# Two short reorderings in a gated cross-attention kernel: ScalarE's copy of maxima ahead of two steps' queries, and two late projections moved to another PSUM bank

## The chip, the cores and the metric

The kernel runs on one core of one Trainium2 chip. The metric is the device time of one execution in microseconds (us); three executions of the kernel before gave a median of 221.14 us (220.16 to 226.08). In what follows PE is TensorE's matmul, PEld its weight load, ACT is ScalarE, DVE is VectorE, POOL is GpSimd, and SP is SyncE, which here only issues DMAs.

## The reference, cut to what matters

32 batches; each has 128 queries of 128 features (`x`) and a context of 77 rows (`ctx_1024`), used both as keys and as values. Attention has 16 heads of 8 features; a feed-forward part with ternary weights follows.

```python
q = _layernorm(x)                                   # queries; keys and values are ctx, unprojected
energy = einsum('nqhd,nkhd->nhqk', q, k)            # 16 heads of 8
attn = softmax(where(mask == 0, -1e20, energy) / sqrt(128), axis=3)
out = einsum('nhql,nlhd->nqhd', attn, v).reshape(N, q_len, 128) @ w_out.T + b_out
x = x + tanh(g_xattn) * out
h = _bitlinear(n, w_fc) + gate * (n @ v.T @ fast_b.T @ u.T)      # n = _layernorm(x)
x = x + tanh(g_ffn) * _bitlinear(relu(h) ** 2, w_proj)
```

## The kernel before, in words

Every engine has its program written out by hand, as a loop over steps 0 to 34, with semaphores between the engines; nothing is scheduled by a tool, so each engine works its rows off in the written order. A step handles one batch in several stages at once: step i takes the scores of batch i, the transposed scores and the exponentials of batch i - 1 (`EXP_LATE`), the product with the values of batch i - 2 (`VALUES_LATE`) and the projection of batch i - 3 (`PROJECT_LATE`). So `LAST_STEP` is 34, and steps 32 to 34 only drain the stages.

One step of PE (line 1107), in order: the scores of group 0 (L1055, in the first four batches L1050 and L1052); the transpose of the maxima of batch i - 1 (L1112); the transposed scores of batch i - 1 (L1066, L1071); the matmuls that subtract the maximum from them (L1080), which wait for ACT's copy of the transposed maxima, `nmaxT` (L638); the scores of groups 2, 1 and 3; the projection of batch i - 3 (L1130); in some steps the transposes of four batches' keys (L984) or queries (L994); the values of batch i - 2 (L1095) and the softmax denominators (L1103).

One step of ACT (line 609): the exponentials of batch i - 1 (L573, two halves); small weight work in some steps; the transposed queries (L537, L542); the normalized queries `q` of the batches that `q_of(i)` lists (L564), which wait for POOL's `shift` (L437); the expanded keys (L548); and the copy `nmaxT` of batch i (L638), which waits for PE's transpose in step i + 1. Step 2 also copies `woT` and `fbT` (L578, L579). Since ACT's copy of batch 2 stands in its step 2, PE's step 3 waits for everything ahead of it there.

One step of DVE (line 814): four maxima over the scores (L774), statistics, the addition of a projection to `X` (L837, semaphore `s_x1`), then `rden`, the reciprocal of the denominators (L843), and the scaling to `on` (L846), which the projection reads. POOL adds thirds of the probabilities for the denominators (L444), spreads the values over the heads (`vx`, L457), adds the bias (L466) and makes `rstd` and `shift` of four batches at a time.

From batch 4 on the scores read `KM` and `QM`, two tiles filled by DMAs that SP issues (L357 for keys, L365 for queries); the first scores of each fourth batch wait for all of them. For batches 4 to 7 these are issued after a long list of loads of `CV` on the same queue, and ahead of 12 more.

PSUM has eight banks: `pST` (four, the transposed scores), `pS` (two, the scores), `pAV` (values and denominators) and `pT` (scores of group 2, transposes). `proj(i)` says where a projection goes: up to step 31 into the tail of `pS[0]`, from step 32 on into columns 256 to 383 of `pAV`. From step 32 on the values, which write the same bank, wait until DVE has read the projection (L1091, L1092). Steps 31 to 34 are also interleaved with the feed-forward part of the first group of four batches: its transposes (L1164 into `pS[0]`), `hidden` (L1171, in pieces after steps 32 and 33 and at the end). After them come the transposes of the second group into `pT`, `project` (L1179) into `pAV`, and a loop over the groups.

Of the kernel before, what the change touches and what calls it, by code (L numbers as in the profile page):

```python
# [4 lines left out]
B, SQ, SK, D = 32, 128, 77, 128  # L5
# [11 lines left out]
BANK = 512  # L17
# [25 lines left out]

STATS_AHEAD, Q_AHEAD, BIAS_AHEAD = 12, 7, 3
EARLY_STATS = {0: (8, 9), 1: (10, 11), 2: (12, 13, 14)}
EARLY_Q = {0: (4, 5, 6), 1: (7,), 2: (8, 9)}

# [12 lines left out]
EXP_LATE, VALUES_LATE, PROJECT_LATE = 1, 2, 3  # L62
LAST_STEP = B - 1 + PROJECT_LATE
# [4 lines left out]
def flamingo_kernel(nc, x, ctx_in, mask, g_xattn, g_ffn, w_out, b_out, fast_b, w_fc, w_proj, u, v, gate,  # L68
# [5 lines left out]
    with ctx:  # L74
# [3 lines left out]
        def pb(name, banks=1):  # L78
            return ctx.enter_context(nc.psum_tensor(name, [128, banks * BANK], f32))

        def sem(name):
            return ctx.enter_context(nc.semaphore(name))
# [85 lines left out]
        pS = [pb(f"pS{n}") for n in range(2)]  # L168
        pAV = pb("pAV")
        pT = pb("pT")  # L170
        st = pST[:].rearrange("p (g c) -> p g c", c=BANK)

        def proj(i):
            return pS[0][:, BANK - SQ:BANK] if i < B else pAV[:, 2 * SQ:3 * SQ]

        pMaxima = [pS[0], pS[1], pT, pS[0]]
        pMaxT = pS[1][:, BANK - SQ // 2:].bitcast(bf16)
# [80 lines left out]
        s_x1 = sem("s_x1")  # L258
# [20 lines left out]
        def wait(eng, semaphore, value):  # L279

            if not isinstance(value, int) or value > 0:
                eng.wait_ge(semaphore, value)
# [4 lines left out]
        def batch(b):  # L287
            return 0 <= b < B
# [4 lines left out]
        def q_of(i):  # L293
            return [b for b in EARLY_Q.get(i, (i + Q_AHEAD,)) if b < B]

# [4 lines left out]
        def keys_of(i):  # L300

            return (i + TG) // TG if i % TG == 0 and (i + TG) // TG < NG else None

        def queries_of(i):

            return (i + 3) // TG if i % TG == 1 and (i + 3) // TG < NG else None

        def queries_late(i):

            return queries_of(i) is not None and i == 1  # L310
# [209 lines left out]
        def _(act):  # L520
# [11 lines left out]
            def transposed_queries(n, bank=pT[:]):  # L532

                act.wait_ge(s_TQ, n + 1)
                wait(act, s_own_q, 16 * GROUPS * (n - 2))
                wait(act, s_S, GROUPS * TG * (n - 1))
                nc.scalar.activation(QTb[n % 2][:].rearrange("p t q -> p (t q)"), bank, ACT.Copy  # L537
                                     ).then_inc(s_QTb, 1)
                wait(act, s_ST, HALVES * TG * (n - 1))
                if n == 0:  # L540
                    nc.scalar.activation(KXb[0][:, GK:], KX[0][:, GK:], ACT.Copy).then_inc(s_KXb, 1)
                nc.scalar.activation(QT[n % 2][:].rearrange("p t q -> p (t q)"), bank, ACT.Copy).then_inc(s_QT, 1)  # L542
# [10 lines left out]
            def rounded_keys(n):  # L553

                act.wait_ge(s_KX, n + 1)
                wait(act, s_own_k, 16 * GROUPS * (n - 2))
                wait(act, s_S, GROUPS * TG * (n - 1))
                nc.scalar.activation(KXb[n % 2][:], KX[n % 2][:], ACT.Copy).then_inc(s_KXb, 1)

            def queries(b):  # L560
                at = b % RING
                act.wait_ge(s_shift, b // TG + 1)
                wait(act, s_TQ, b // TG)
                nc.scalar.activation(q[:, b % TG], X[:, b], ACT.Identity, bias=shift[:, at:at + 1],  # L564
                                     scale=rstd_ok[:, at:at + 1]).then_inc(s_qn, 1)

            def exponentials(b, h):

                pair = slice(h * GROUPS // HALVES, (h + 1) * GROUPS // HALVES)
                act.wait_ge(s_ST, HALVES * b + h + 1)  # L570
                if h == 0:
                    wait(act, s_av, b - 1)
                nc.scalar.activation(PT[b % 2][:, pair].rearrange("r g j q -> r g (j q)"),  # L573
                                     st[0:JR, pair, 0:NJ * SQ], ACT.Exp, scale=float(D) ** -0.5).then_inc(s_exp, 1)

            def w_out_and_fast():
                act.wait_ge(s_small_pe, 1)
                nc.scalar.activation(woT[:], pT[:, 0:D], ACT.Copy)  # L578
                nc.scalar.activation(fbT[:], pT[0:RANK, D:D + RANK], ACT.Copy).then_inc(s_small_ev, 1)  # L579

            def u_weights():
                act.wait_ge(s_small_pe, 2)
                nc.scalar.activation(uT[:], pT[0:RANK, :], ACT.Copy).then_inc(s_small_ev, 1)

            def fast_product():
                act.wait_ge(s_small_pe, 3)
                nc.scalar.activation(bv[:], pT[0:RANK, 0:D], ACT.Copy).then_inc(s_small_ev, 1)

            def low_rank():
                act.wait_ge(s_small_pe, 4)  # L590
                nc.scalar.activation(lowrank[:], pT[:], ACT.Copy, scale=gains[:, 2:3]).then_inc(s_small_ev, 1)

            def scale_fc():
                act.wait_ge(s_rounded, 1)
                for n in range(HB):
                    cols = slice(HID + n * D, HID + (n + 1) * D)
                    last = nc.scalar.activation(tern[:, cols], tern[:, cols], ACT.Copy, scale=scale[:, n:n + 1])
                last.then_inc(s_ternary, 1)

            def scale_proj():  # L600
                act.wait_ge(s_rounded, 2)
                nc.scalar.activation(tern[:, 0:HID], tern[:, 0:HID], ACT.Copy, scale=scale[:, HB:]
                                     ).then_inc(s_ternary, 1)

            def w_proj():
                act.wait_ge(s_wT_pe, 2)
                nc.scalar.activation(w2T[:].rearrange("p t e -> p (t e)"), pT[:], ACT.Copy).then_inc(s_w2T, 1)

            def step(i):
                if i > 0 and keys_of(i - 1) is not None:  # L610
                    rounded_keys(keys_of(i - 1))
                if batch(i - EXP_LATE):
                    exponentials(i - EXP_LATE, 0)
                    exponentials(i - EXP_LATE, 1)
                if i == SMALL_STEPS[0]:
                    w_out_and_fast()
                if i == SMALL_STEPS[1]:
                    u_weights()
                if i == SMALL_STEPS[2]:
                    fast_product()  # L620
                if i == SMALL_STEPS[3]:
                    low_rank()
                if i == SCALE_FC:
                    scale_fc()
                if i == SCALE_PROJ:
                    scale_proj()
                if i == TURN_PROJ:
                    w_proj()
                if queries_of(i) is not None and not queries_late(i):
                    transposed_queries(queries_of(i))  # L630
                for b in q_of(i):
                    queries(b)
                if keys_of(i) is not None:
                    expanded_keys(keys_of(i))
                if batch(i):
                    act.wait_ge(s_maxT, i + 1)
                    wait(act, s_ST, HALVES * (i - 1))
                    nc.scalar.activation(nmaxT[i % 2][:], pMaxT, ACT.Copy).then_inc(s_nmaxT, 1)  # L638
                if queries_late(i):
                    transposed_queries(queries_of(i))  # L640

# [21 lines left out]
            for i in range(LAST_STEP + 1):  # L663
                step(i)
                if i == B - 1:
                    normalized(0, pS[0][:])
# [289 lines left out]
        def _(pe):  # L956
# [129 lines left out]
            def values(b):  # L1086

                pe.wait_ge(s_vx, b + 1)
                pe.wait_ge(s_exp, HALVES * (b + 1))
                wait(pe, s_on, b)  # L1090
                if b + VALUES_LATE >= B:  # L1091
                    pe.wait_ge(s_x1, b)  # L1092
                for j in range(NJ):
                    for g in range(GROUPS):
                        nc.tensor.matmul(pAV[g * GD:(g + 1) * GD, 0:SQ], vx[b % 2][:, j, g], PT[b % 2][:, g, j],  # L1095
                                         start=(j == 0), stop=(j == NJ - 1))
# [63 lines left out]
            def group_transposes(n, bank):  # L1160
                pe.wait_ge(s_xn, n + 1)
                wait(pe, s_xnT, n)
                for t in range(TG):
                    last = nc.tensor.transpose(bank[:, t * SQ:(t + 1) * SQ], xn[:, t], ident[:])  # L1164
                last.then_inc(s_fT, 1)
# [49 lines left out]
                    hidden(0, range(2, 3))  # L1215
            hidden(0, range(3, HB))
            pe.wait_ge(s_w2T, 1)
            group_transposes(1, pT[:])
            pe.wait_ge(s_x1, B)
            project(0)  # L1220
# [52 lines left out]
```

## Time and profile before

| | |
|---|---|
| median of 3 executions | 221.14 us (220.16 to 226.08) |
| the profiled execution's own time | 220.38 us |
| its span, first to last instruction | 218.2 us, so 2.2 us lie around it |
| mean granted clock of PE | 0.991 of full speed |
| PE busy | 201.6 us, 92% of the span |
| DVE, POOL, ACT busy | 170.4, 130.3, 125.6 us |

A profile row gives a start within the span and a duration in us, or a group with its count; what stands in brackets is the engine's idle time just before the row and who ended it. The granted clock is that of PE, as a share of full speed (1.00 is 2.4 GHz, 0.50 is 1.2 GHz).

### The profile page before, as it was taken

What the parts mean: (1) busy time and instruction counts of PE and PEld (TensorE: products, weight loads), DVE (VectorE), ACT (ScalarE), POOL (GpSimd) and SP (SyncE); (2) the same over time, 40 slices, a digit from 0 to 9 for tenths busy, and PEclk for the clock granted to TensorE, in tenths of its full rate; (3) what the DMA queues carried; (4) which work ended last, traced back from release to release, by engine and by line L of the source; (5) the groups of instructions that cost most, each with busy time, mean ns of one, the idle gap of its engine ahead of it and who ended that gap; (6) DMA issues with size and microseconds to landing.
All of it is one profiled execution on the core that took longest, in us unless ns stands there. A gap on an engine that the chain in (4) does not pass through costs nothing.

```text
span 218.2 us, 7956 instructions
## 1 busy us (share of the span) xinstructions
PE 201.6 (92%) x3008; PEld 138.6 (63%) x3008; DVE 170.4 (78%) x494; ACT 125.6 (58%) x237; POOL 130.3 (60%) x207
## 2 busy tenths in 40 slices
PE   7978889899899998988999999899899999999994
PEld 2334557576576656665766766667486687668764
DVE  4799648888898889699798989995679667876652
ACT  1787347867857857946976955455225324522540
POOL 7695798679769758899989895848210111011000
PEclk9999979999999999999999999999999999999999
DMA  6986936451247446220120120000001101110111
GB/s 165 182 161 117 255 102 146 110 159 30 63 117 141 118 99 124 70 53 0 31 57 3 25 66 3 3 3 3 0 2 53 48 0 48 48 48 0 48 48 48
DMA packets 25313, 15.25 MB, mean 70 GB/s; under 512 B 3135, under 2 KB 23712, under 8 KB 25280
## 3 DMA queue, kind: packets, MB, share of 16 engines
q1 hardware_dynamic: 23520, 14.32, 27.8%
q8 instruction: 22, 0.36, 0.7%
q10 hardware_dynamic: 1152, 0.25, 0.6%
q0 software_dynamic: 608, 0.23, 0.6%
q14 instruction: 11, 0.09, 0.1%
HBM read 9.54 MB, written 2.10 MB: 53 GB/s over the span
## 4 chain that ended last, share of the span: by engine, by line
PE 67%; DVE 17%; issue 5%; DMA 5%; POOL 3%; ACT 1%; DVEq 0%; ACTq 0%; POOLq 0%
PE pAV L1179 12%; PE pAV L1095 11%; DVE rden L843 7%; PE pAV L1103 6%; PE pST L1171 6%; PE pS L1055 6%; PE pS L1171 6%; PE pST L1071 4%; DVE nmax L774 4%; DMA headv<-in_headv_dram 3%; PE pS L1130 3%; PE pST L1066 2%; PE pT L1055 2%; PE pT L994 2%; PE pST L1080 2%
## 5 line engine op out<-in xcount | busy, mean ns | idle before, releaser
L444 POOL TENSOR_TENSOR PT<-PT 104x256 f32<-104x256 f32 x64 | 46.8, 731 | 22.1 <-ACT PT L573 21.8
L573 ACT ACTIVATE PT<-pST 104x768 f32<-104x768 f32 x64 | 48.4, 810 | 17.8 <-PE pST L1080 17.8
L843 DVE RECIPROCAL rden<-pAV 128x128 f32<-128x128 f32 x32 | 30.6, 956 | 18.9 <-PE pAV L1103 18.8
L774 DVE TENSOR_REDUCE nmax<-pS 128x4 bf16<-128x312 f32 x96 | 43.9, 467 | 0.3 <-PE pS L1130 0.3
L457 POOL TENSOR_TENSOR vx<-CV,headv 104x384 f32<-104x384 f32 x32 | 32.5, 1017 | 3.1 <-issue 3.1
L1055 PE MATMUL pS<-KM,QM 128*128 128x312 bf16 x84 | 24.9, 304 | 6.5 <-DVE nmax L774 6.4
L517 POOL TENSOR_TENSOR frstd<-fveps,minus_half 128x4 f32<-128x4 f32 x6 | 6.0, 1008 | 40.6 <-DVE fveps L791 40.6
L1095 PE MATMUL pAV<-PT,vx 104*32 104x128 f32 x768 | 28.2, 281 | 1.6 <-POOL vx L457 0.6
L1179 PE MATMUL pAV<-w2T,r 128*128 128x128 f32 x240 | 28.3, 275 | 0.0
L1179 PEld LDWEIGHTS pAV<-w2T,r 128*128 128x128 f32 x240 | 27.6, 192 | 0.5 <-issue 0.5
L650 ACT ACTIVATE r<-pS 128x512 f32<-128x512 f32 x16 | 9.6, 597 | 30.4 <-PE pS L1171 30.4
L1071 PE MATMUL pST<-QT,KX 32*104 32x128 f32 x768 | 26.5, 268 | 0.0
L1071 PEld LDWEIGHTS pST<-QT,KX 32*104 32x104 f32 x768 | 25.0, 166 | 0.0
L857 DVE TENSOR_TENSOR r<-r 128x512 f32<-128x512 f32 x32 | 21.9, 690 | 3.3 <-ACT r L650 2.5
L1095 PEld LDWEIGHTS pAV<-PT,vx 104*32 104x32 f32 x768 | 19.5, 111 | 5.8 <-issue 2.4
L1055 PEld LDWEIGHTS pS<-KM,QM 128*128 128x128 bf16 x84 | 8.1, 97 | 20.4 <-DVE nmax L774 14.5
L1103 PE MATMUL pAV<-PT,headv 104*32 104x128 f32 x512 | 20.4, 277 | 0.0
L774 DVE TENSOR_REDUCE nmax<-pT 128x4 bf16<-128x312 f32 x32 | 15.1, 470 | 3.1 <-PE pT L1052 1.8
L638 ACT ACTIVATE nmaxT<-pS 128x128 bf16<-128x128 bf16 x32 | 9.0, 281 | 14.6 <-PE pS L1112 14.6
L564 ACT ACTIVATE q<-X,shift,rstd_ok 128x128 f32<-128x128 f32 x32 | 15.3, 494 | 2.3 <-POOL shift L437 2.3
L1171 PE MATMUL pST<-xnT,w1T 128*128 128x512 f32 x32 | 15.3, 595 | 0.0
L1171 PE MATMUL pS<-xnT,w1T 128*128 128x512 f32 x32 | 15.2, 596 | 0.0
(157 smaller groups left out, 346.4 us busy)
## 6 DMA issues: line engine op xcount, KB each, us to landing
CV<-in_ctx_dram SPq DMA_DIRECT2D x24, 104.0 KB
KM<-KXb SPq DMA_DIRECT2D x28, 78.0 KB, 2.4
out_dram<-X SPq DMA_DIRECT2D x7, 256.0 KB, 2.3
CV<-in_ctx_dram SPq DMA_DIRECT2D x12, 100.0 KB
QM<-QTb SPq DMA_DIRECT2D x28, 32.0 KB, 1.9
CV<-in_ctx_dram SPq DMA_DIRECT2D x16, 52.0 KB
C<-in_ctx_dram SPq DMA_DIRECT2D x1, 616.0 KB
X<-in_x_dram SPq DMA_DIRECT2D x2, 256.0 KB, 3.7
```

Of the source, the lines that this page charges most:

```text
L444: nc.gpsimd.tensor_tensor(PT2[b % 2][:, pair], PT[b % 2][:, pair, 0], PT[b % 2][:, pair, 1], ALU.add).then_inc(s_PT2, 1)
L457: nc.gpsimd.tensor_tensor(vx[b % 2][:], CV[:, b].rearrange("r j (g c) -> r j g c", c=GD), headv[:].unsqueeze(1).unsqueeze(1).broadcast_to( ...
L573: nc.scalar.activation(PT[b % 2][:, pair].rearrange("r g j q -> r g (j q)"), st[0:JR, pair, 0:NJ * SQ], ACT.Exp, scale=float(D) ** -0.5).t ...
L774: nc.vector.tensor_reduce(nmax[b % 2][:, g, 0:GH], pMaxima[g][:, 0:GK].rearrange("p (j v k) -> p v j k", j=NJ, k=KJ), AX.XY, ALU.max, nega ...
L843: nc.vector.reciprocal(rden[:], pAV[:, SQ:2 * SQ]).then_inc(s_rden, 1)
L857: nc.vector.tensor_tensor(r2[:, j], r[:, j], r[:, j], ALU.mult).then_inc(s_sq, 1)
L1055: nc.tensor.matmul(place[:, 0:GK], QM[p][g][:, t], KM[p][g][:, t], start=True, stop=True).then_inc(s_S, 1)
L1071: nc.tensor.matmul(st[0:JR, g, j * SQ:(j + 1) * SQ], KX[p][rows, block_:block_ + JR], QT[p][rows, t], start=False, stop=False, skip_group_ ...
L1095: nc.tensor.matmul(pAV[g * GD:(g + 1) * GD, 0:SQ], vx[b % 2][:, j, g], PT[b % 2][:, g, j], start=(j == 0), stop=(j == NJ - 1))
L1103: last = nc.tensor.matmul(pAV[g * GD:(g + 1) * GD, SQ:2 * SQ], headv[:], probs[:, g], start=first, stop=not first)
L1171: nc.tensor.matmul(pH[j], w1T[:, j * 128:(j + 1) * 128], xnT[:], start=True, stop=True).then_inc(s_H, 1)
L1179: last = nc.tensor.matmul(bank[:, t * D:(t + 1) * D], r2[:, j, t * SQ:(t + 1) * SQ], w2T[:, j], start=(j == 0 and t == tiles_[0]), stop=(j ...
```

## The change

Four places. In step 2 the query of batch 9 is taken out and put into step 3, ahead of that of batch 10 (`EARLY_Q`). In steps 2 and 3, and only there, ACT's queries come after the copy `nmaxT` and no longer ahead of it. The projections of batches 29 and 30 (steps 32, 33) go to the last 128 columns of `pT` and no longer to `pAV`; that of batch 31 stays in `pAV`. With this the values of batches 30 and 31 no longer wait for `s_x1`, and the transposes of the second group, which write `pT`, wait for `s_x1` of batch 30.

```diff
-EARLY_Q = {0: (4, 5, 6), 1: (7,), 2: (8, 9)}
+EARLY_Q = {0: (4, 5, 6), 1: (7,), 2: (8,), 3: (9, 10)}
...
         def proj(i):
-            return pS[0][:, BANK - SQ:BANK] if i < B else pAV[:, 2 * SQ:3 * SQ]
+            if i < B:
+                return pS[0][:, BANK - SQ:BANK]
+            return pT[:, BANK - SQ:BANK] if i < LAST_STEP else pAV[:, 2 * SQ:3 * SQ]
...
-                for b in q_of(i):
+                for b in q_of(i) if i not in (2, 3) else ():
                     queries(b)
...
                     nc.scalar.activation(nmaxT[i % 2][:], pMaxT, ACT.Copy).then_inc(s_nmaxT, 1)
+                for b in q_of(i) if i in (2, 3) else ():
+                    queries(b)
...
                 wait(pe, s_on, b)
-                if b + VALUES_LATE >= B:
-                    pe.wait_ge(s_x1, b)
                 for j in range(NJ):
...
             pe.wait_ge(s_w2T, 1)
+            pe.wait_ge(s_x1, B - 1)
             group_transposes(1, pT[:])
```

On ACT, from the exponentials of step 2 to those of step 4 (line numbers of the changed kernel are up to 5 higher). Before:

```order
L573 ACTIVATE PT<-pST 104x768 [waits s_ST] x2
L578 ACTIVATE woT<-pT 128x128 [waits s_small_pe]
L579 ACTIVATE fbT<-pT 16x16
L564 ACTIVATE q<-X,shift,rstd_ok 128x128 [waits s_TQ,s_shift] x2
L638 ACTIVATE nmaxT<-pS 128x128 [waits s_ST,s_maxT]
L573 ACTIVATE PT<-pST 104x768 [waits s_av,s_ST]
L573 ACTIVATE PT<-pST 104x768 [waits s_ST]
L564 ACTIVATE q<-X,shift,rstd_ok 128x128 [waits s_TQ,s_shift]
L638 ACTIVATE nmaxT<-pS 128x128 [waits s_ST,s_maxT]
L573 ACTIVATE PT<-pST 104x768 [waits s_av,s_ST]
```

On ACT with the change, the same stretch:

```order
L576 ACTIVATE PT<-pST 104x768 [waits s_ST] x2
L581 ACTIVATE woT<-pT 128x128 [waits s_small_pe]
L582 ACTIVATE fbT<-pT 16x16
L641 ACTIVATE nmaxT<-pS 128x128 [waits s_ST,s_maxT]
L567 ACTIVATE q<-X,shift,rstd_ok 128x128 [waits s_TQ,s_shift]
L576 ACTIVATE PT<-pST 104x768 [waits s_av,s_ST]
L576 ACTIVATE PT<-pST 104x768 [waits s_ST]
L641 ACTIVATE nmaxT<-pS 128x128 [waits s_ST,s_maxT]
L567 ACTIVATE q<-X,shift,rstd_ok 128x128 [waits s_TQ,s_shift] x2
L576 ACTIVATE PT<-pST 104x768 [waits s_av,s_ST]
```

The first `nmaxT` has moved from behind two queries to ahead of one, and the second from behind one query to ahead of two.

On PE, steps 32 to 34, from the projection of batch 29 on. Before:

```order
L1130 MATMUL pAV<-woT,on 128x128 [waits s_x1,s_on]
L1095 MATMUL pAV<-PT0,vx0 32x128 [waits s_on,s_x1,s_exp,s_vx]
...
L1171 MATMUL pS1<-xnT,w1T 128x512 [waits s_xnT,s_nmaxT]
L1171 MATMUL pS0<-xnT,w1T 128x512
L1130 MATMUL pAV<-woT,on 128x128 [waits s_x1,s_on]
L1095 MATMUL pAV<-PT1,vx1 32x128 [waits s_on,s_x1,s_exp,s_vx]
...
L1130 MATMUL pAV<-woT,on 128x128 [waits s_x1,s_on]
L1171 MATMUL pST<-xnT,w1T 128x512 [waits s_xnT]
L1164 MATMUL pT<-ident,xn 128x128 [waits s_xnT,s_xn,s_w2T]
```

On PE with the change, the same rows:

```order
L1133 MATMUL pT<-woT,on 128x128 [waits s_x1,s_on]
L1098 MATMUL pAV<-PT0,vx0 32x128 [waits s_on,s_exp,s_vx]
...
L1174 MATMUL pS1<-xnT,w1T 128x512 [waits s_xnT,s_nmaxT]
L1174 MATMUL pS0<-xnT,w1T 128x512
L1133 MATMUL pT<-woT,on 128x128 [waits s_x1,s_on]
L1098 MATMUL pAV<-PT1,vx1 32x128 [waits s_on,s_exp,s_vx]
...
L1133 MATMUL pAV<-woT,on 128x128 [waits s_x1,s_on]
L1174 MATMUL pST<-xnT,w1T 128x512 [waits s_xnT]
L1167 MATMUL pT<-ident,xn 128x128 [waits s_xn,s_xnT,s_x1,s_w2T]
```

No row has moved; two projections have another bank, two rows have lost the wait for `s_x1`, and the last one has got it.

## Rows read from the trace of the kernel before

**Rows 1.** The page: PE's granted clock in 40 slices; chain by engine; a group of POOL.
```profile
PEclk9999979999999999999999999999999999999999
...
PE 67%; DVE 17%; issue 5%; DMA 5%; POOL 3%; ACT 1%; DVEq 0%; ACTq 0%; POOLq 0%
...
L444 POOL TENSOR_TENSOR PT<-PT 104x256 f32<-104x256 f32 x64 | 46.8, 731 | 22.1 <-ACT PT L573 21.8
```
**Rows 2.** The chain in order of time, around step 3: start, duration, what.
```profile
27.80 0.17 ACT nmaxT L638
...
28.02 0.37 PE pST L1080 x4
```
**Rows 3.** Timeline of ACT, steps 2 to 4: start, duration, [idle before <-releaser].
```profile
26.93 0.88 ACT L564 ACTIVATE q<-X,shift,rstd_ok 128x128 f32<-128x128 f32 x2 [1.10 <-POOL shift L437]
27.71 0.26 ACT L638 ACTIVATE nmaxT<-pS 128x128 bf16<-128x128 bf16 x1
...
33.04 0.28 ACT L638 ACTIVATE nmaxT<-pS 128x128 bf16<-128x128 bf16 x1 [2.73 <-PE pS L1112]
34.42 1.51 ACT L573 ACTIVATE PT<-pST 104x768 f32<-104x768 f32 x2 [1.10 <-PE pST L1080]
```
**Rows 4.** Timeline of PE, steps 3 and 4.
```profile
25.86 0.23 PE L1112 MATMUL pS<-identb,nmax 128*128 128x128 bf16 x1
...
26.22 0.82 PE L1071 MATMUL pST<-QT,KX 32*104 32x128 f32 x24
28.02 0.37 PE L1080 MATMUL pST<-nmaxT,selmax 32*104 32x384 bf16 x4 [0.97 <-ACT nmaxT L638]
...
30.16 1.51 PE L1095 MATMUL pAV<-PT,vx 104*32 104x128 f32 x24
...
32.46 0.44 PE L1055 MATMUL pS<-KM,QM 128*128 128x312 bf16 x1
...
35.74 0.86 PE L1095 MATMUL pAV<-PT,vx 104*32 104x128 f32 x24
```
**Rows 5.** DMAs of L365: the last one for batches 4 to 7; all 28.
```profile
L365 SPq DMA_DIRECT2D QM<-QTb x1: 597/597/597, 28.1 to 28.1; - x1
...
DMA to landing us min/median/max: 3.1/3.1/3.1
...
DMA to landing us min/median/max: 1.8/1.9/3.5
```
**Rows 6.** A stretch: busy PE, PEld, DVE, ACT, POOL, then PE's clock, DMA share, GB/s.
```profile
30.08:33.50 3.42, 3.42 (x52) 2.46 (x54) 1.59 (x3) 0.51 (x2) 3.34 (x6) 0.50 0.45 127
```
**Rows 7.** Timeline of PE, step 8, which has key transposes as step 4 has.
```profile
49.01 0.31 PE L1055 MATMUL pS<-KM,QM 128*128 128x312 bf16 x1
...
51.87 0.54 PE L1095 MATMUL pAV<-PT,vx 104*32 104x128 f32 x12
```
**Rows 8.** Timeline of POOL: denominators' sums of batch 1; last of batch 31.
```profile
28.72 0.73 POOL L444 TENSOR_TENSOR PT<-PT 104x256 f32<-104x256 f32 x1
...
153.35 0.72 POOL L444 TENSOR_TENSOR PT<-PT 104x256 f32<-104x256 f32 x1
```
**Rows 9.** Timeline of PE, steps 32 and 33.
```profile
150.69 0.49 PE L1130 MATMUL pAV<-woT,on 128*128 128x128 f32 x2
151.66 0.86 PE L1095 MATMUL pAV<-PT,vx 104*32 104x128 f32 x24 [0.47 <-ACT PT L573]
...
...
154.71 0.38 PE L1130 MATMUL pAV<-woT,on 128*128 128x128 f32 x2
155.67 0.86 PE L1095 MATMUL pAV<-PT,vx 104*32 104x128 f32 x24 [0.58 <-DVE X L837]
```
**Rows 10.** Timeline of DVE, steps 32 and 33.
```profile
151.22 0.29 DVE L837 TENSOR_TENSOR X<-pAV,X 128x128 f32<-128x128 f32 x1 [0.86 <-PE pAV L1130]
...
154.00 0.29 DVE L846 TENSOR_TENSOR on<-pAV,rden 128x128 f32<-128x128 f32 x1
...
155.24 0.28 DVE L837 TENSOR_TENSOR X<-pAV,X 128x128 f32<-128x128 f32 x1
```

## The prediction, made before the changed kernel was run

> **What bounds the kernel now.** I read the chain that ended last first, by engine and then in order of time: PE holds two thirds of it, DVE 17%, ACT 1% [rows 1]. So PE's idle time, and what holds PE's rows back, is what counts. Then I went to the two places of the change in the chain, and from there to the timelines of PE, ACT and DVE, to see which wait ends last. POOL is not a bound in the steps between: its largest group stood idle 22.1 us waiting for ACT's exponentials [rows 1], so it follows when the others come earlier.
>
> Place one is step 3. The chain goes through ACT's copy of the maxima into PE's subtraction [rows 2], ahead of which PE was idle 0.97 us [rows 4]. ACT had the transposed maxima from 26.09 on (25.86 + 0.23) [rows 4], but its queue stood 1.10 us for POOL's shift and then made two queries, and the copy began only at 27.71 [rows 3]. Behind this gap PE's granted clock fell to 0.50, that is 1.2 GHz, from 30.08 to 33.50 [rows 6]; it is the one dent that the page's row of the clock shows [rows 1].
>
> Place two is steps 32 and 33. Ahead of the values PE was idle 0.47 us and 0.58 us [rows 9]. The first is put down to ACT's exponentials in the row, but what came last is DVE's addition of the projection, which ran from 151.22 to 151.51 [rows 10] just ahead of the 151.66. The second is DVE's addition of 155.24 to 155.52, which had stood behind other DVE work [rows 10].
>
> **Step 3: the copy.** ACT is free at 25.83 (26.93 less the 1.10 idle) [rows 3] and the maxima are there at 26.09, so the copy can be done by about 26.4 and PE's subtraction starts when its transposed scores end, at 27.04 (26.22 + 0.82) [rows 4]: 0.97 us earlier. The values of step 3 then start at 29.19 in place of 30.16. They and the denominators took 2.30 us at half clock (30.16 to 32.46) [rows 4, 6], so 1.15 at full. The denominators wait for POOL's sum, which ends at 29.45 (28.72 + 0.73) [rows 8]; that is ahead of their turn. PE would be ready for step 4 at 29.19 + 1.15 = 30.34, 2.1 us before its 32.46.
>
> But something else is late next: the first scores of step 4 wait for the DMAs that fill QM. The last of them is issued at 28.1 and lands 3.1 us later [rows 5], at 31.2. SP's queue waits for nothing that the change moves, so this time stays. I take 31.3 as the start of step 4, a gain of 32.46 - 31.3 = 1.16 us, with a new idle gap of about 0.9 us on PE.
>
> Here a rule can be weighed. The last QM took 3.1 us to land where the median of the 28 is 1.9 [rows 5]; with 1.9 it would land at 30.0, PE would be ready later than that, and the gain at step 4 would be 32.46 - 30.34 = 2.12 in place of 1.16. I take the row, and keep 2.12 as the upper end. The Trainium skill, "DMA: Bandwidth & Descriptors", section "Issuing engines are not separate DMA queues", says that transfers from all issuing engines run on the same 16 DMA engines and interleave; by it the loads issued right behind the last QM slow it in the changed kernel too, and the sum stays at 1.16.
>
> **Step 4: the clock.** From its first scores to its values step 4 took 35.74 - 32.46 = 3.28 us [rows 4], part of it at half clock. Step 8 does the same work with key transposes at full clock in 51.87 - 49.01 = 2.86 us [rows 7]. If the fall does not come in the changed kernel, 0.42 us more is gained, and the early part comes to 1.16 + 0.42 = 1.58 us.
>
> **The queries that moved.** Two queries (0.88 us for two [rows 3]) now stand in step 3 behind the copy that waits for PE's step 4. Before, ACT was idle 1.10 us between that copy and the next exponentials [rows 3]; two queries fill 0.88 of it. So they cost nothing, with 0.22 us to spare; without that cover they would cost up to 0.88. The query of batch 8 starts, as before, when POOL's shift is there, at 26.93, and ends by 27.4 [rows 3], while PE's subtraction of 27.04 to 27.41 still runs. POOL and PE read the queries of batches 9 and 10 a step or more later.
>
> **Steps 32 and 33.** The values no longer wait for DVE's addition. What they still wait for is done: `on`, which the projection ahead of them needed too, the exponentials, and POOL's last sum, which ends at 154.07 (153.35 + 0.72) [rows 8]. So they follow the projection at once: 0.47 us in step 32 and 0.58 us in step 33 [rows 9], together 1.05. Does step 33 keep the first 0.47? Its projection waits for `on`, which ends at 154.29 [rows 10] and moves with the values, and for PE's hidden block between, which moves too. DVE's second addition is then off the path, and it is over long before the end of step 34, where the new wait of the second group's transposes asks for it: 155.52 [rows 10] at the latest, and PE gets there only after the values of 155.67 [rows 9], their denominators, two hidden blocks and a projection. That wait costs nothing; if DVE were that late, the whole 0.58 would be lost again. The reading and writing of `pT` for `pAV` has the same shapes and I cost it at nothing. The lower bound of this part is 0 (were DVE's reciprocal and scaling, which end at 154.29 [rows 10], the true limit of both steps), the upper one 1.05.
>
> **The sum.** 1.58 + 1.05 = 2.63 us against the profiled execution's own 220.38 us: 217.75, and I say 217.7 us. The median shown is 0.76 us above the profiled execution and the lowest 0.22 below, and the range has to cover that.
>
> **Rivals.**
> - *The clock falls all the same.* If the low stretch stays at 30.08 to 33.50, step 4 from 31.3 gets 2.2 us of half clock, 1.1 us of work, where before it got 1.04 us of it (32.46 to 33.50), 0.52 of work: the early gain is 0.58, the total 1.63, and the time 218.8 us. If it only moves behind the new 0.9 us gap, into steps that before ran at 1.00, a stretch as long as the old (3.42 us [rows 6]) costs 1.71 us: the early part is 1.58 - 1.71 = -0.13, the total 0.92, and the time 219.5. For it speaks that the new gap is nearly as long as the old one; against it, that the new one has the values and denominators of step 3 close ahead of it, where the old one had the transposed scores ahead and scores behind. [...]
> - *The DMA lands earlier*, or PE gets through step 3 with the gain of 2.12: 2.12 + 0.42 + 1.05 = 3.59, 216.8 us. Against it speaks that nothing of the change touches SP's queue.
> - *Only one place pays.* If the late part gives nothing, 220.38 - 1.58 = 218.8. If the early part gives nothing (the DMA at step 4 lands as late as 32.4, as PE's first scores began then), 219.3.
> - *Slower than before.* The new gap at step 4, followed by DVE's waits in steps 4 and 5, lets the clock fall for several stretches. Each us at 0.50 costs 0.5 us, so it takes over 2.63 / 0.5 = 5.3 us beyond the old low stretch, which the forecast had removed, to end above 220.38; two stretches like the old and a half of one (8.5 us) would give 217.75 + 4.3 = 222.0. Against it: in the whole trace of before the clock fell once [rows 1], and the gaps of 0.47 and 0.58 us in steps 32 and 33 [rows 9] did not do it.
>
> **How the numbers follow.** Forecast (217.7, within half a us): 0.50. Clock falls all the same (218.8 to 219.5): 0.26. DMA earlier (216.8): 0.08. Only one place pays (218.8 to 219.3): 0.10. Slower than before: 0.04. Nothing of the two (220.4): 0.02. The range of 216.4 to 219.8 takes in the first four with the spread of the runs and leaves out about 0.13. A change of 2%, about what a measurement of this kernel can tell from none, is 4.4 us of 221.14: 216.7 or less for faster. That takes the larger part of the third case or a low run of the first: 0.08. Slower by 2% needs over 225.5, about 15 us of half clock: 0.02. Within 2%: 0.90.
>
> **What would show it.** In the changed profile: ACT's copy near 26.1 and ahead of the query; PE's subtraction near 27.0 without idle time ahead of it; an idle gap of about 0.9 us ahead of the first scores of step 4, ended by a DMA, with these near 31.3; a granted clock of 1.00 from 26 to 36; the exponentials of step 4 not behind queries; the values of step 4 near 34.1; the values of steps 32 and 33 right behind their projections. I am wrong if PE starts step 4 at another time than the landing, if the clock row shows 0.50 anywhere behind step 2, if DVE's reciprocal takes over the waits of steps 32 and 33, or if POOL or ACT in steps 5 to 31 stretch a step so that the early gain is smaller in step 31 than in step 5.

## The result, and the profile after

The changed kernel took 219.28 us (median of 22 runs, 217.92 to 224.82), the kernel before 220.59 us (22 runs, 218.71 to 226.78). The ratio is 0.9957, with a 95% interval of 0.9937 to 0.9976: about 0.95 us faster (0.0043 of 220), where 2.7 us were forecast. The time lies inside the range, but the gain is a third of the one worked out. The ratio leaves out the slow runs, those over 1.5% above the fastest of their kernel, and the profiled execution of the changed kernel (223.43 us, PE's clock at 0.50 from 14 to 34 us) is one of them, so the lines below are of a second profiled execution of the same kernel (218.39 us; the run `e3_whole_again` below), whose clock was 1.00 throughout.

The page: the granted clock, the chain by engine, and the POOL group of [rows 1].

```profile
PEclk9999999999999999999999999999999999999999
...
PE 69%; DVE 17%; DMA 5%; issue 5%; POOL 2%; ACT 1%; DVEq 0%; ACTq 0%; POOLq 0%
...
L447 POOL TENSOR_TENSOR PT<-PT 104x256 f32<-104x256 f32 x64 | 47.0, 735 | 20.7 <-ACT PT L576 20.3
```

The timeline of ACT in steps 2 to 4, which answers to [rows 3]:

```profile
26.66 0.28 ACT L641 ACTIVATE nmaxT<-pS 128x128 bf16<-128x128 bf16 x1 [0.30 <-PE pS L1115]
27.46 0.49 ACT L567 ACTIVATE q<-X,shift,rstd_ok 128x128 f32<-128x128 f32 x1 [0.53 <-POOL shift L440]
...
32.22 0.28 ACT L641 ACTIVATE nmaxT<-pS 128x128 bf16<-128x128 bf16 x1 [2.87 <-PE pS L1115]
32.40 0.87 ACT L567 ACTIVATE q<-X,shift,rstd_ok 128x128 f32<-128x128 f32 x2
33.34 1.51 ACT L576 ACTIVATE PT<-pST 104x768 f32<-104x768 f32 x2
```

The copy no longer stands behind POOL's shift, and two queries fill the place in front of the exponentials without any idle time behind them, as forecast. The timeline of PE in steps 3 and 4, which answers to [rows 4]:

```profile
26.76 0.82 PE L1076 MATMUL pST<-QT,KX 32*104 32x128 f32 x24
27.41 0.33 PE L1085 MATMUL pST<-nmaxT,selmax 32*104 32x384 bf16 x4
...
29.51 0.86 PE L1098 MATMUL pAV<-PT,vx 104*32 104x128 f32 x24
31.82 0.31 PE L1060 MATMUL pS<-KM,QM 128*128 128x312 bf16 x1 [1.02 <-DMA QM<-QTb]
...
34.81 0.86 PE L1098 MATMUL pAV<-PT,vx 104*32 104x128 f32 x24
```

PE's wait of 0.97 us for the copy [rows 4] is gone, and 1.02 us now stand ahead of step 4, ended by the DMA. That DMA, the last one of L368 for batches 4 to 7, answers to [rows 5]:

```profile
L368 SPq DMA_DIRECT2D QM<-QTb x1: 590/590/590, 28.6 to 28.6; - x1
...
DMA to landing us min/median/max: 3.2/3.2/3.2
```

In steps 32 and 33, which answer to [rows 9], both projections go to `pT` and the values follow at once:

```profile
149.86 0.49 PE L1133 MATMUL pT<-woT,on 128*128 128x128 f32 x2
150.27 0.86 PE L1098 MATMUL pAV<-PT,vx 104*32 104x128 f32 x24
...
153.32 0.38 PE L1133 MATMUL pT<-woT,on 128*128 128x128 f32 x2
153.64 0.86 PE L1098 MATMUL pAV<-PT,vx 104*32 104x128 f32 x24
```

From the first of these projections to the second it is 153.32 - 149.86 = 3.46 us, before it was 154.71 - 150.69 = 4.02 [rows 9]. On paper, then, every row of the forecast is there, about half a us late since the values of step 2 are (24.30 and not 23.75): no copy wait, a wait of about 1 us for the DMA, a full clock, and both late waits gone. Still, two thirds of the gain are missing.

### The profile page after: what moved, and what is told of

Its sections match the earlier page's. It is cut to its first block, busy times and chain, and to the rows that moved or that the text cites. A ratio compares the mean times of both kernels' runs of the same rounds, so it can differ in the third digit from the quotient of the medians.

```text
span 221.3 us, 7954 instructions
## 1 busy us (share of the span) xinstructions
PE 206.6 (93%) x3007; PEld 141.3 (64%) x3008; DVE 170.5 (77%) x494; ACT 125.8 (57%) x237; POOL 129.7 (59%) x207
## 4 chain that ended last, share of the span: by engine, by line
PE 74%; DVE 15%; issue 4%; DMA 3%; SPq 2%; ACT 1%; DVEq 0%; ACTq 0%
PE pAV L1182 12%; PE pAV L1098 11%; DVE rden L848 7%; PE pAV L1106 6%; PE pS L1174 6%; PE pST L1174 6%; PE pST L1076 6%; PE pS L1060 5%; DVE nmax L779 4%; PE pS L1133 3%; DMA X<-in_x_dram 3%; PE pST L1071 2%; PE pT L999 2%; PE pST L1085 2%; PE pT L1060 2%
## 5 line engine op out<-in xcount | busy, mean ns | idle before, releaser
L1076 PE MATMUL pST<-QT,KX 32*104 32x128 f32 x768 | 28.3, 282 | 0.0
L1076 PEld LDWEIGHTS pST<-QT,KX 32*104 32x104 f32 x768 | 26.8, 177 | 0.1
```

What stands on the lines that cost most here:

```text
L1076: nc.tensor.matmul(st[0:JR, g, j * SQ:(j + 1) * SQ], KX[p][rows, block_:block_ + JR], QT[p][rows, t], start=False, stop=False, skip_group_ ...
```

## The experiments

Three theories for the first runs, in these names in the expectations. **A**: the clock decides; where it falls, the early half (ScalarE's order) gives nothing, and where it does not, the forecast's gain is there. **B**: the early half pays its 1.58 us, and it is the late half (the two projections) that gives little. **C**: the load of QM takes the whole early gain, whatever the clock.

**The two halves apart, and the whole once more.** The late half alone leaves ScalarE's program as before:

```diff
-            return pS[0][:, BANK - SQ:BANK] if i < B else pAV[:, 2 * SQ:3 * SQ]
+            if i < B:
+                return pS[0][:, BANK - SQ:BANK]
+            return pT[:, BANK - SQ:BANK] if i < LAST_STEP else pAV[:, 2 * SQ:3 * SQ]
...
-                if b + VALUES_LATE >= B:
-                    pe.wait_ge(s_x1, b)
...
+            pe.wait_ge(s_x1, B - 1)
```

> Only the late half of the change: the projections of batches 29 and 30 in the bank of the transposes, no wait for DVE's addition ahead of the values of steps 32 and 33; ScalarE's order is that of before. Theory A (the late half pays whatever the clock does, the early half is given back to the clock): 1.0 to 1.2 us faster than before, ratio about 0.995, and about as fast as the whole change. Theory B (the early half pays its 1.58 us, and the late half gives little): no more than 0.3 us faster, ratio 0.999 or more. In the profile both expect the values of steps 32 and 33 right behind their projections; B expects that the time comes back in step 34.

The early half alone has ScalarE's order and nothing else:

```diff
-EARLY_Q = {0: (4, 5, 6), 1: (7,), 2: (8, 9)}
+EARLY_Q = {0: (4, 5, 6), 1: (7,), 2: (8,), 3: (9, 10)}
...
-                for b in q_of(i):
+                for b in q_of(i) if i not in (2, 3) else ():
...
+                for b in q_of(i) if i in (2, 3) else ():
+                    queries(b)
```

> Only the early half: ScalarE's copy of the maxima ahead of the queries in steps 2 and 3, the query of batch 9 a step later; the projections as before. Theory A: within 0.4 us of before, ratio 0.998 to 1.002, because in most runs TensorE's clock is at half speed somewhere in the first 40 us in both kernels, and the 0.97 us of waiting that goes there comes back as work at half clock. Theory B: 1.4 to 1.7 us faster, ratio about 0.993. Theory C (the load of QM that step 4 waits for takes the whole gain, whatever the clock): within 0.4 us of before in runs without a fall of the clock too, with an idle gap ahead of the first scores of step 4 as long as the one that went.

The third is the changed kernel itself.

> The whole change once more, for a profile of an undisturbed run and for more times with their clocks. Theory A: 0.8 to 1.2 us faster than before; runs with a mean granted clock of 0.998 or more near 218.0 us, runs with 0.976 near 219.5 us, so that the clock of a run, not the order on ScalarE, says which time comes out. Theory C: the same times whatever the clock. In the profile A expects one or more stretches at half clock in the first 40 us.

The last two columns give the median, and the number, of the runs with like mean granted clock.

| | median, us | ratio to before (95%) | runs at a mean clock of 0.99 and more | runs at 0.975 to 0.977 |
|---|---|---|---|---|
| before | 220.54 | | 219.30 (11 runs) | 220.43 (8) |
| early half alone | 220.12 | 1.0008 (0.9981 to 1.0036) | 219.29 (4) | 220.25 (5) |
| late half alone | 218.67 | 0.9946 (0.9916 to 0.9976) | 218.25 (7) | 219.15 (2) |
| both | 218.84 | 0.9951 (0.9921 to 0.9981) | 218.14 (6) | 219.35 (4) |

The late half gives all of it, and the early half nothing, at a full clock as at a lower one. B falls with the ratios, A with the two right-hand columns: the clock is worth about 1 us (0.9 to 1.2 between the columns), but in all four kernels alike. That also goes against what C said of the third run, the same times whatever the clock. What C says of the load is left, and the late half's profile shows why, on PE in steps 3 and 4:

```profile
28.68 0.37 PE L1082 MATMUL pST<-nmaxT,selmax 32*104 32x384 bf16 x4 [0.97 <-ACT nmaxT L640]
30.82 0.86 PE L1095 MATMUL pAV<-PT,vx 104*32 104x128 f32 x24
32.64 0.31 PE L1057 MATMUL pS<-KM,QM 128*128 128x312 bf16 x1 [0.53 <-DMA QM<-QTb]
```

With ScalarE's old order, and a clock that is full here, PE waits for the copy (0.97 us) **and** then still for the DMA (0.53 us). The landing pins the start of step 4 in both kernels; taking the first wait away lengthens the second. The landing itself is not at one time: the last QM was issued at 29.3 here and landed 3.3 us later, with both halves at 28.6 and 3.2 us later.

**The landing taken away.** If the landing were the whole limit, earlier loads should set the early half's gain free. SP issues the next X, keys and queries ahead of the list of twelve loads:

```diff
             load_c(2)
-            load_pairs(1)
             load_x(3)
             own_keys(1)
             own_queries(1)
+            load_pairs(1)
             load_pairs(2)
```

Once in the kernel before, once in the changed one, and as a third run the changed kernel with the gap of step 4 filled by dummy matmuls, for what is left of A:

> The kernel before, with one list of loads on SyncE's queue put later: those of the value rows of batches 4 to 7 (12 DMAs) stand behind the filling of KM and QM for batches 4 to 7 and no longer ahead of it. Theory C (the first scores of step 4 wait for the last QM in most runs, with either order on ScalarE; it waited 0.53 us for it in a run with before's order and 1.02 us with the new one): QM lands near 27 us, the wait is gone, and about 0.5 us is gained on before, ratio 0.997 to 0.999. Theory A (the clock takes what the early half brings, the load does not matter): within 0.3 us of before. Both expect the 0.97 us of idle time ahead of the subtraction of step 3, since ScalarE's order is the old one.

> The whole change with the same list of loads put later. Theory C: the wait of about 1.0 us at step 4 is gone, and with it the copy ahead of the queries pays: 1.0 us faster than the whole change, 2.1 to 2.3 us faster than before, ratio 0.989 to 0.991; against the same loads with before's order on ScalarE and the old projections it is 1.7 us faster, 1.2 of them from the late half. Theory A: no faster than the whole change (ratio 0.995), since the clock takes it back.

```diff
+                if i == TG:
+                    pe.wait_ge(s_smax, GROUPS * TG)
+                    keep_busy(4, pT[:])
```

> The whole change, with four matmuls on zeros (0.21 us each at full clock) ahead of the first scores of step 4, where TensorE waits 1.02 us for QM; the loads stand as before. They do nothing for the result. Theory C: the same time as the whole change within 0.3 us, ratio 0.994 to 0.996: the matmuls lie in the wait and step 4 still starts when QM has landed. Theory A: fewer runs whose mean clock is 0.976 or 0.984, since the gap is filled, and so 0.3 to 0.8 us faster in the median than the whole change.

Before with the loads ahead: ratio 1.0024 (0.9984 to 1.0063). The whole change with them: 218.31 us, ratio 0.9941 (0.9913 to 0.9968), at best half a us better than the whole change. So C as I had put it, with 0.5 and 1.0 us to be gained, missed in both runs: the wait for the DMA is gone and next to nothing comes of it. PE's timeline of before with the loads ahead shows what is late next:

```profile
31.51 0.31 PE L1055 MATMUL pS<-KM,QM 128*128 128x312 bf16 x1
...
33.83 0.31 PE L1055 MATMUL pS<-KM,QM 128*128 128x312 bf16 x1 [0.46 <-DVE nmax L774]
...
38.59 0.31 PE L1055 MATMUL pS<-KM,QM 128*128 128x312 bf16 x1 [0.68 <-DVE nmax L774]
```

Step 4 starts without a wait, and inside steps 4 and 5 PE waits for DVE's maxima, which free the bank of the scores. In the whole change with the loads ahead PE waits for them in steps 3, 4 and 5, 0.65, 0.41 and 0.42 us.

The dummy matmuls, which first wait for DVE's maxima of batch 3, made it worse: 219.77 us, ratio 0.9988 (0.9959 to 1.0016), and of its 12 runs not one had a mean clock of 0.99 or more. In its profile the clock fell at 13 us, long before them, and PE came to them only at 32.19, when QM had landed (by 28.7 + 2.9 = 31.6): there was no gap to fill, and step 4 began 0.87 us later (33.06 - 32.19). So A's gain did not come, but what the dummies would do in a gap is not shown:

```profile
32.19 1.04 PE L966 MATMUL pT<-blank 128*128 128x512 bf16 x4
33.06 0.30 PE L1060 MATMUL pS<-KM,QM 128*128 128x312 bf16 x1
```

**DVE's fills.** What delays these maxima? At the end of steps 2 to 4 DVE copies the masks into KM and QM (two copies each), ahead of the maxima of the next step. DVE's timeline in the whole change, in steps 4 and 5:

```profile
36.17 0.96 DVE L848 RECIPROCAL rden<-pAV 128x128 f32<-128x128 f32 x1 [0.80 <-PE pAV L1106]
37.17 0.29 DVE L851 TENSOR_TENSOR on<-pAV,rden 128x128 f32<-128x128 f32 x1
37.38 0.81 DVE L771 COPY QM<-mask_thirds 128x512 bf16<-128x512 bf16 x2
38.10 0.47 DVE L779 TENSOR_REDUCE nmax<-pS 128x4 bf16<-128x312 f32 x1
```

and PE's, which waits for that maximum:

```profile
38.63 0.31 PE L1060 MATMUL pS<-KM,QM 128*128 128x312 bf16 x1 [0.74 <-DVE nmax L779]
...
39.80 0.86 PE L1098 MATMUL pAV<-PT,vx 104*32 104x128 f32 x24
```

In the late half alone the same place costs 0.20 us, behind copies of 0.49 us and not 0.81:

```profile
37.92 0.49 DVE L768 COPY QM<-mask_thirds 128x512 bf16<-128x512 bf16 x2
...
38.86 0.31 PE L1057 MATMUL pS<-KM,QM 128*128 128x312 bf16 x1 [0.20 <-DVE nmax L776]
...
40.02 0.86 PE L1095 MATMUL pAV<-PT,vx 104*32 104x128 f32 x24
```

The step before it is the same, the whole change first and the late half second:

```profile
32.08 1.29 DVE L771 COPY QM<-mask_thirds 128x512 bf16<-128x512 bf16 x2
...
33.39 0.48 DVE L768 COPY QM<-mask_thirds 128x512 bf16<-128x512 bf16 x2
```

The new order brings these copies forward, and there they take longer: POOL has rows of 104x256 and 128x128 from 32.03 to 33.21 beside the first pair; in the late half the last of these ended at 33.29, ahead of the second pair. The chain from PE's denominators through reciprocal, scaling, fill and maximum back to PE is thus a second limit just behind the landing. To move it, the fills go ahead of the maxima of group 2 in the same step:

```diff
+                    fill_keys(0, (2, 3))
+                if i in (3, 4):
+                    fill_queries(0, ((0, 1), (2, 3))[i - 3])
                 if batch(i):
                     maxima(i, 2)
...
-                if i == 2:
-                    fill_keys(0, (2, 3))
-                if i == 3:
-                    fill_queries(0, (0, 1))
-                if i == 4:
-                    fill_queries(0, (2, 3))
```

Five runs with it: with the loads ahead in the whole change and in the late half alone; then with the fills alone, in the whole change, in the late half, and in the whole change once more. D has the landing and DVE's fills as the limits and the copy as a third one behind them, E no worth for the early half at all; F and G ask the same of the fills alone.

> The whole change, with two things more: SP issues the loads of the next X, keys and queries ahead of the long list of pairs (the QM loads land some 5 us earlier), and DVE's fills of KM and QM in steps 2 to 4 stand ahead of the step's maxima of group 2 and no longer at the step's end. Theory D (steps 3 and 4 are held by the landing of QM and, nearly level with it, by DVE's fills, which delay the maxima of group 0; ACT's copy is only a third limit behind them): with both out of the way the copy's place pays, no DMA and no DVE wait stands ahead of the first scores of steps 3 and 4, the values of step 4 come by 34.3 or earlier (34.8 in the whole change), the run is 0.5 to 1.0 us faster than e8, and the ratio to before is 0.987 to 0.991. Rival E (the early half never pays, since step 2's start on POOL's spread of the values sets the stretch): as e8 within 0.2 us, ratio 0.992 to 0.995.

> As e7, with the copy of maxima behind the queries as in the kernel before (the two late projections in the bank of the transposes are kept). Theory D: PE waits about 0.9 us for ACT's copy in step 3 and nothing of it is hidden, the values of step 4 come 0.5 to 1.0 us later than in e7, ratio to before 0.992 to 0.996. Rival E: as e7 within 0.2 us.

> The whole change with DVE's fills moved alone; SP's loads stay as they are. Theory D: the landing of QM at 31.2 to 32.6 still binds, PE waits 0.9 us or more for it ahead of the first scores of step 4, ratio 0.994 to 0.997 as for the whole change. Rival E: the same; if DVE's fills were the whole limit and the landing none, 0.5 us faster than the whole change, ratio 0.991 to 0.994.

> The late half, and DVE's fills moved as in e9, with the copy of maxima behind the queries as in the kernel before. Theory F (the copy's place is worth 0.5 to 0.8 us as soon as DVE's fills do not stand between `on` and the maxima of group 0 in steps 3 to 5, where they give back in step 5 what step 4 gained): 0.5 to 0.8 us slower than e11, ratio to before 0.993 to 0.996; PE waits for ACT's copy in step 3, and the values of step 5 come 14.7 to 15.2 us behind those of step 2 (14.1 in e9). Rival G (the fills alone pay, and the copy's place nothing, since the landing of QM holds step 4 in both): as e11 within 0.2 us, ratio 0.990 to 0.992.

> The kernel of e9 once more, beside e10 on the same chip: the whole change with DVE's fills moved. Theory F: ratio to before 0.990 to 0.992, no DVE wait ahead of the last scores in step 5, 0.5 to 0.8 us faster than e10. Rival G: the same ratio, and as e10 within 0.2 us.

| fills moved, and | median, us | ratio to before (95%) | runs at 0.99 and more | at 0.974 to 0.977 |
|---|---|---|---|---|
| loads ahead, whole change | 218.42 | 0.9917 (0.9883 to 0.9951) | 217.63 (1) | 218.53 (5) |
| loads ahead, late half | 218.95 | 0.9949 (0.9917 to 0.9980) | 219.30 (2) | 218.89 (3) |
| whole change | 218.06 | 0.9912 (0.9879 to 0.9946) | 217.46 (4) | 218.69 (2) |
| late half | 218.50 | 0.9914 (0.9881 to 0.9946) | 217.29 (2) | 218.50 (4) |
| whole change, again | 217.45 | 0.9896 (0.9841 to 0.9952) | 216.71 (3) | 219.16 (2) |

The fills alone are worth about a us: 217.03 us in the middle of the seven runs of the whole change at 0.99 and more, where the whole change had 218.14. With the old order it is as much: 217.29 (2 runs), where the late half had 218.25. D, which expected no gain from the fills alone, misses there; what its text has as the case of DVE's fills being the limit (0.991 to 0.994) is what was measured. PE's timeline of this kernel in steps 4 and 5 still has a wait for the DMA, but none for DVE's maxima in step 5:

```profile
31.61 0.31 PE L1057 MATMUL pS<-KM,QM 128*128 128x312 bf16 x1 [0.61 <-DMA QM<-QTb]
...
37.34 0.43 PE L1057 MATMUL pS<-KM,QM 128*128 128x312 bf16 x2
...
38.66 0.86 PE L1095 MATMUL pAV<-PT,vx 104*32 104x128 f32 x24
```

Does the copy's place pay once the fills are gone? With the loads ahead too, the whole change is 0.5 us faster than the late half (218.42 against 218.95), as D expected, but the two intervals overlap, and in the late half's profile PE waited 0.34 us for the copy where D had about 0.9. With the fills alone it is 0.4 to 1.05 us by the medians and both signs by like clock: not decided between F and G. One thing the late half's profile with the fills does show: there PE did not wait for the copy at all, with the old order. POOL, ACT and PE at step 3:

```profile
26.95 0.20 POOL L439 TENSOR_TENSOR shift<-mv,rstd_neg 128x4 f32<-128x4 f32 x1
```
```profile
27.39 0.86 ACT L566 ACTIVATE q<-X,shift,rstd_ok 128x128 f32<-128x128 f32 x2
28.16 0.25 ACT L640 ACTIVATE nmaxT<-pS 128x128 bf16<-128x128 bf16 x1
```
```profile
28.54 0.33 PE L1079 MATMUL pST<-nmaxT,selmax 32*104 32x384 bf16 x4
```

POOL's shift comes when its own chain allows, PE's turn when PE's steps 0 to 2 allow; in this execution PE's step 3 came late (its clock had been at half for most of 13 to 24 us) and the queries were through in time. So the 0.97 us of [rows 4] is no fixed size either: with the old order it was 0.97 in two profiles and 0.56, 0.34 and 0 in three others.

## Why the prediction missed

Where the gain of the early half goes is seen in one table: the start of the values of steps 3, 4 and 5 behind that of step 2, in us, from PE's timelines.

| | step 2 at | step 3 | step 4 | step 5 |
|---|---|---|---|---|
| before, as profiled | 23.75 | 6.41 | 11.99 | 16.86 |
| late half alone (old ScalarE order) | 24.41 | 6.41 | 10.95 | 15.61 |
| both | 24.30 | 5.21 | 10.51 | 15.50 |
| both, fills moved (first run) | 24.52 | 5.18 | 9.81 | 14.14 |

The rows of step 2 for the first three kernels of the table, and that of step 5 for the first:

```profile
23.75 0.86 PE L1095 MATMUL pAV<-PT,vx 104*32 104x128 f32 x24 [0.59 <-POOL vx L457]
40.61 0.86 PE L1095 MATMUL pAV<-PT,vx 104*32 104x128 f32 x24
...
24.41 0.86 PE L1095 MATMUL pAV<-PT,vx 104*32 104x128 f32 x24 [0.31 <-POOL vx L459]
...
24.30 0.86 PE L1098 MATMUL pAV<-PT,vx 104*32 104x128 f32 x24 [0.85 <-POOL vx L460]
```

Against the late half alone, which has before's order up to here, the new order is 1.20 us ahead in step 3, 0.44 in step 4 and 0.11 in step 5. The DMA takes the first part, DVE's fill the second. Even the 0.44 is not the copy's alone: both kernels start step 4 as QM lands, and in these two executions it landed 0.71 us apart (32.64 - 24.41 = 8.23 behind step 2 against 31.82 - 24.30 = 7.52). The first two kernels of the table have the same order, and by step 5 the profiled execution of before is 1.25 us behind (16.86 - 15.61). So, as far as these two executions show, most of the 1.58 us forecast lies between a disturbed execution and another of the same order.

- **"Step 3: the copy", failed.** Its rows came true one by one (copy ahead of the query, subtraction without idle time, wait for the DMA of about 0.9 us, here 1.02), but the term 32.46 - 31.3 = 1.16 did not. The mistake is the 32.46. It was the start of step 4 in the one profiled execution, in which a half-clock stretch [rows 6] had pushed PE past the landing. Where the clock is full, before's order reaches step 4 early as well and waits for the same DMA (0.53 us in the late half alone). The term compared a DMA-bound start with a start late for another reason, and called the difference the copy's. In its place the two profiles have 0.44 us at step 4 and 0.11 at step 5, and the runs of the early half alone show no gain: a ratio of 1.0008, which is between 0.4 us faster and 0.8 us slower, where 1.58 us were forecast.
- **"Step 4: the clock", failed.** The 0.42 rested on the fall coming from the gap at step 3. A fall behind that gap was seen in that one execution. In eleven of the other twelve profiled executions the clock first fell between 13 and 20 us, ahead of step 3, with either order on ScalarE, and in the twelfth, the second profile of the changed kernel, nowhere. In the runs of the first table before took 219.09 and 219.40 us at a mean clock of 1.000 and 219.01 to 219.72 at 0.992, and the early half alone repeats these times (219.00 to 219.49 at 0.99 and more). The rival in which the fall moves behind the gap at step 4 did not come either: the gap of 1.02 us there was followed by 1.00 in all slices, and in the late half's profile the clock stayed at 1.00 behind both gaps, 0.97 and 0.53 us.
- **"SP's queue waits for nothing that the change moves", not contradicted.** The landing was not earlier in the changed kernel (3.2 us after the issue, 3.1 in [rows 5]). Its time is not 31.2 in every execution: the last QM was issued at 28.1 in [rows 5], at 28.6 in the second profile, and at 28.1 to 29.6 over all profiles with the loads in their old place, with either order on ScalarE. What made it slow is open. The prediction took it to be the loads right behind it. For that it drew on the Trainium skill, "DMA: Bandwidth & Descriptors", section "Issuing engines are not separate DMA queues", which says that transfers started by different engines run on the same 16 DMA engines and interleave. With the twelve loads put behind the last QM, so that still more stood right behind it, it landed 1.9 us after its issue in all four runs; loads behind it are not enough.
- **"The queries that moved", held**: 0.87 us for two, with the exponentials right behind.
- **"Steps 32 and 33", held.** 1.05 us forecast; the late half alone gave 219.30 - 218.25 = 1.05 at 0.99 and more, and 1.28 at 0.975 to 0.977. That the first agrees to the last digit is luck: by the interval of the ratio it is 0.5 to 1.9 us. DVE's second addition is off the path.
- **The rivals.** "Only one place pays (the early part gives nothing because the DMA lands as late as PE)" was given 219.3 us and, with its twin, 0.10; 219.28 was measured. That the time agrees so closely is luck, since the changed kernel's runs lie near 218.1 us at a full clock and 219.6 at the lower one. The reason given was half of the right one: the landing, but at 31.8 and not at 32.4, and without DVE's part. It got too little chance: for it spoke the rows already shown, the 31.2 of the landing against the 30.16 + 1.15 = 31.3 at which PE would have been ready at a full clock with the old order. I never made that sum for the kernel before. By it the copy's wait was worth 0.1 us and not 1.16. The DMA that lands earlier did not come.
- **What got no price**: DVE's chain in steps 4 and 5, which only the rival "Slower than before" names, in passing. The kernel before had 0.52 us of this wait in step 5, one step behind [rows 4]:

```profile
39.44 0.31 PE L1055 MATMUL pS<-KM,QM 128*128 128x312 bf16 x1 [0.52 <-DVE nmax L774]
```

What stays open: the worth of the copy's place with the fills moved (between nothing and about 1 us), what makes the last QM slow to land, and what lets the clock fall in one execution and not in the next.

## What to carry to other kernels

Before a wait's removal is credited, work out the unchanged kernel's path without whatever disturbed its one profiled execution (a low clock above all): if the next wait already ends last there, the removal only moves idle time. Then follow the gain through the next steps, not only to the first wait: here it was 1.20 us, then 0.44, then 0.11. A wait with nothing behind it until the end, such as the two late ones, pays in full.

## What the runs showed of the hardware

The prediction had no term for DVE's fills. The same copy takes 0.28 us or three times that; the group of eight in the whole change (ns, min/median/max):

```profile
L771 DVE COPY QM<-mask_thirds x8: 277/540/825, 16.0 to 37.6; 128x512 bf16<-128x512 bf16 x8
```

One of the longest cases is in the whole change with the loads ahead. DVE's timeline has, for two copies which take 0.87 us in the whole change,

```profile
27.21 2.00 DVE L764 COPY KM<-key_thirds 128x1248 bf16<-128x1248 bf16 x2
```

and POOL's beside it:

```profile
26.94 0.73 POOL L447 TENSOR_TENSOR PT<-PT 104x256 f32<-104x256 f32 x1
27.62 1.25 POOL L460 TENSOR_TENSOR vx<-CV,headv 104x384 f32<-104x384 f32 x1
28.82 0.98 POOL L447 TENSOR_TENSOR PT<-PT 104x256 f32<-104x256 f32 x1
```

DVE's pair ends at 29.21, 0.39 us after POOL's spread had made way for the next row (28.82), which is a little less than the shortest such copy (0.47), and the spread itself took 1.25 us where the mean of the 32 is 1.0. The Trainium skill, "SBUF — State Buffer", section "Who interferes with whom", says that a DVE copy in a mode that uses two ports shares a pair of ports with GpSimd as an exclusive lock, and that the one which comes second waits for the other's whole instruction. These rows agree with it as far as they go: both engines' rows are longer where they meet, and the copies end about a copy's length behind POOL's row. No run here takes POOL's work away, so that the lock is the reason is not shown. As measured, a copy on DVE's critical chain, beside a busy POOL, was up to three times as long as its shortest row.
